# Two attention stages of a fused two-layer kernel: mask by matmul, one ring of exponentials, values a step later, and the segments of a turn in another order

## The chip, the cores and the metric

The kernel runs as one program on 1 core of one Trainium2 chip. The metric is the device time of that core in microseconds. Three runs took 2427.95, 2428.11 and 2430.07 us; the median is 2428.11.

## What is computed

Two layers over x (2 x 1024 tokens of 512), with a context of 2 x 2048 rows of 256. Each layer is a cross-attention block and a feed-forward block with residuals:

```
x = x + L0_xattn(layernorm(x), ctx)     # 16 heads of 32
x = x + L0_ffn(layernorm(x))            # one expert of eight, gelu, scaled by a router probability
x = x + L1_xattn(layernorm(x), ctx, ctx)
x = x + L1_ffn(layernorm(x))            # product of int8-quantised operands

# L0_xattn:
att  = q k^T * scale, causal mask;      y  = softmax(att) v      # own tokens, 1024 keys
attc = qc kc^T * scale;                 y += softmax(attc) vc    # context, 2048 keys
return y Wp + bp
# L1_xattn: softmax(q k^T * scale) v over the 2048 context keys, then Wo, bo
```

## The kernel before

The program is a chain of stages with a barrier between them: keys and values of the context (`ctx`), queries, keys and values of the tokens (`tok`), a short stage that works out one shift per query for the softmax (`shift_rows`, `sh0`), a check that normally does nothing (`exact_shifts`), the first attention stage (`att0`), the feed-forward stage (`ffn`), `sh1`, a second check, the second attention stage (`att1`) and the quantised product (`qnt`). Every engine's order is written out by hand; semaphores link them.

**The attention stage** (`attention`, lines 732 to 1048) handles four heads of one batch element at a time, as segments: a segment has its keys, values and queries in SBUF (`Segment`, line 697). A *turn* of `att0` is the causal segment `own` (1024 keys) and the context segment `ctx` (2048 keys) of the same four heads; there are 8 turns. A turn of `att1` is two context segments of different heads; there are 4 turns. Within a segment the queries come in two *chunks* of 512, and a chunk goes through its keys in *steps* of 128. A context chunk has 16 steps, an own chunk 4 or 8; the last four steps of an own chunk lie on the diagonal, and start `cut` columns further right (0, 128, 256, 384). So `att0` has 44 steps a turn, `att1` 64.

A step, for scores transposed as keys x queries:

- TensorE, line 877: 16 score matmuls (4 heads x 4 bands of 32 keys). The operands have 97 rows: three products of high and low halves, and a last row that carries the shift (a constant in the keys, the negated bound in the queries). They go to PSUM in two *units* of two heads each; there are 3 slots for units.
- ScalarE, line 963: one exponential over 128x1024 for each unit, into the SBUF tile `pt` (a ring of 5 steps). The first step of a chunk goes into the accumulator `acc` instead (`exps`, line 796).
- GpSimd, line 994: on a diagonal step, a select that sets what lies above the diagonal to zero, in the exponentials.
- TensorE, line 898: 4 value matmuls in f32 (8 instructions) into the PSUM bank `po`.
- VectorE, line 1023: `acc += pt`, one add for each half of the heads; for some steps TensorE sums over the keys directly into the bank `pden` instead (`PE_SUMS`, line 892).

At the end of a chunk, a fixed number of steps after it (the `LAG_` constants, applied by `over_turns`, line 805): TensorE sums `acc` over the keys into `pden` (line 907), ScalarE copies `po` and `pden` to SBUF (931, 936), VectorE takes the reciprocal of 128x512 in two halves (1029, 1034) and multiplies (1040). The segment that is last in a turn is `final`: its result is added to the other's (GpSimd, 979, `att0` only), split into a high f16 part (ScalarE, 948) and a low one (GpSimd, 986), and stored.

**TensorE's order** around step i is: the scores of the units 2i+3 and 2i+4, the values of step i, and where due the closing sum:

```
for i in range(S):
    for u in (2 * i + SLOTS, 2 * i + SLOTS + 1):
        ...
    values(n, i)
    after(i)
```

The scores of unit u wait for the exponential of unit u-3, whose slot they take. The scores of a turn's first step of a segment also wait until that segment's operands are loaded.

**Reloads.** SyncE waits until the values of a segment's last step are done (line 836), then issues the loads of that segment for the next turn: 18 transfers of 128 KB, the values (1 MB) and the shift row for a context segment, 12, 512 KB and the shift row for the own segment.

**In `shift_rows`** (line 346) VectorE multiplies squared norms of queries (128x1024, twice for each set) by a bound of the keys (line 370), ScalarE takes the root, VectorE scales it to f16 rows (373), and SyncE stores these (404). GpSimd fills the last row of the keys of both segments with a constant (395); SyncE first issues the loads of the first segment.

## Time and profile before

| | us |
|---|---|
| median of three runs | 2428.11 |
| the profiled execution, its own time | 2429.84 |
| its span, first to last instruction | 2428.0 |
| TensorE matmul busy | 2096.7 (86%) |
| VectorE busy | 1757.4 (72%) |
| ScalarE busy | 1425.3 (59%) |
| GpSimd busy | 410.0 (17%) |
| adds of exponentials, VectorE, line 1023 | 1038.5, 912 instructions |
| exponentials into `pt`, ScalarE, line 963 | 1013.2, 1120 instructions |
| reciprocals, VectorE, lines 1029 and 1034 | 83.7 and 81.7, 48 instructions each |
| selects on the diagonal into `pt`, GpSimd, line 994 | 55.2, 56 instructions |

The mean granted TensorE clock was 0.948 of full speed. Busy shares over the whole span mix stages with different bounds; the attention stages lie between about 453 and 1208 us and between 1757 and 2299 us of the span. Consecutive instructions of an engine overlap a little, so the distance from start to start is what one costs, not its length.

### The profile page before, as it was taken

What the parts mean: (1) busy time and instruction counts of PE and PEld (TensorE: products, weight loads), DVE (VectorE), ACT (ScalarE), POOL (GpSimd) and SP (SyncE); (2) the same over time, 40 slices, a digit from 0 to 9 for tenths busy, and PEclk for the clock granted to TensorE, in tenths of its full rate; (3) what the DMA queues carried; (4) which work ended last, traced back from release to release, by engine and by line L of the source; (5) the groups of instructions that cost most, each with busy time, mean ns of one, the idle gap of its engine ahead of it and who ended that gap; (6) DMA issues with size and microseconds to landing.
All of it is one profiled execution on the core that took longest, in us unless ns stands there. A gap on an engine that the chain in (4) does not pass through costs nothing. (4 is left out here: it accounts for less than half of the span.)

```text
span 2428.0 us, 52564 instructions
## 1 busy us (share of the span) xinstructions
PE 2096.7 (86%) x20204; PEld 844.8 (35%) x20204; DVE 1757.4 (72%) x1858; ACT 1425.3 (59%) x1697; POOL 410.0 (17%) x366
## 2 busy tenths in 40 slices
PE   6996998499898898899669999999299999999675
PEld 3443444133333233333234444444133333333233
DVE  4555553699999999999744333331589998999787
ACT  3222221498898898898632313131199998999621
POOL 2241322201201201111012111110300000000033
PEclk9998999699999999999879999999699999999887
DMA  4656322414214214212042101000422222220041
GB/s 157 205 188 204 124 104 104 104 28 102 69 34 102 67 37 102 58 45 67 12 146 104 53 18 52 17 28 7 102 49 67 67 67 68 67 67 11 26 162 69
DMA packets 159335, 191.76 MB, mean 79 GB/s; under 512 B 18968, under 2 KB 121368, under 8 KB 158072
## 3 DMA queue, kind: packets, MB, share of 16 engines
q1 hardware_dynamic: 159120, 188.69, 27.3%
q8 instruction: 160, 2.62, 0.5%
q14 instruction: 55, 0.45, 0.1%
HBM read 117.15 MB, written 71.50 MB: 78 GB/s over the span
## 5 line engine op out<-in xcount | busy, mean ns | idle before, releaser
L1023 DVE TENSOR_TENSOR att_acc<-att_acc,att_pt 128x1024 f32<-128x1024 f32 (+2 forms) x912 | 1038.5, 1212 | 69.1 <-PE att_po L898 43.5
L963 ACT ACTIVATE att_pt<-att_sc 128x1024 f32<-128x1024 f32 (+3 forms) x1120 | 1013.2, 1017 | 54.5 <-PE att_sc L877 43.0
L877 PE MATMUL att_sc<-keys_ctx_q,keys_ctx_k 97*32 97x512 f16 x8192 | 559.5, 382 | 37.8 <-ACT att_pt L963 23.7
L898 PE MATMUL att_po<-att_pt,keys_ctx_v 128*32 128x512 f32 x3840 | 497.1, 593 | 0.0
L877 PEld LDWEIGHTS att_sc<-keys_ctx_q,keys_ctx_k 97*32 97x32 f16 x8192 | 204.0, 96 | 504.5 <-issue 239.7
L898 PEld LDWEIGHTS att_po<-att_pt,keys_ctx_v 128*32 128x32 f32 x3840 | 115.8, 110 | 139.4 <-issue 60.2
L986 POOL TENSOR_TENSOR att_yl<-att_t_out,att_yh 128x512 f16<-128x512 f32 x32 | 46.3, 1448 | 533.9 <-ACT att_yh L948 533.9
L1465 DVE TENSOR_TENSOR ffn_htl<-ffn_h,ffn_hth 128x512 f16<-128x512 f32 x64 | 48.2, 761 | 101.3 <-POOL ffn_hth L1396 101.3
L877 PE MATMUL att_sc<-keys_own_q,keys_own_k 97*32 97x512 f16 (+3 forms) x1536 | 87.9, 334 | 32.6 <-ACT att_pt L963 18.4
L963 ACT ACTIVATE att_acc<-att_sc 128x1024 f32<-128x1024 f32 x96 | 99.4, 1048 | 24.1 <-PE att_sc L877 22.3
L979 POOL TENSOR_TENSOR att_t_out<-att_t_out,att_y_self 128x512 f32<-128x512 f32 x16 | 34.1, 2134 | 441.6 <-DVE att_t_out L1040 441.6
L892 PE MATMUL att_pden<-att_pt,const_ones 128*32 128x512 f32 x832 | 107.6, 593 | 0.0
L1470 DVE SCALAR_TENSOR_TENSOR ffn_tmp<-ffn_main,ffn_b 128x512 f32<-128x512 f32 x16 | 11.1, 692 | 130.4 <-PE ffn_main L156 130.4
L154 PE MATMUL ffn_main<-ffn_xth,ffn_w1h 128*128 128x512 f16 x256 | 99.8, 390 | 0.0
L154 PE MATMUL ffn_main<-ffn_w2h,ffn_hth 128*128 128x512 f16 x256 | 97.7, 382 | 2.0 <-DVE ffn_htl L1465 2.0
L156 PE MATMUL ffn_main<-ffn_xth,ffn_w1l 128*128 128x512 f16 x256 | 99.3, 388 | 0.0
L155 PE MATMUL ffn_main<-ffn_xtl,ffn_w1h 128*128 128x512 f16 x256 | 99.2, 388 | 0.0
L155 PE MATMUL ffn_main<-ffn_w2l,ffn_hth 128*128 128x512 f16 x256 | 97.8, 382 | 0.0
L156 PE MATMUL ffn_main<-ffn_w2h,ffn_htl 128*128 128x512 f16 x256 | 97.6, 381 | 0.0
L1332 ACT ACTIVATE ffn_h<-ffn_main,ffn_b 128x512 f32<-128x512 f32 x64 | 43.9, 687 | 90.7 <-PE ffn_main L156 84.2
L1396 POOL CAST ffn_hth<-ffn_h 128x512 f16<-128x512 f32 x64 | 47.0, 737 | 296.2 <-ACT ffn_h L1332 296.2
L314 POOL TENSOR_TENSOR ctx_sq<-ctx_kh 128x512 bf16<-128x512 f16 x64 | 65.5, 1039 | 136.8 <-ACT ctx_kh L303 136.3
(223 smaller groups left out, 2824.2 us busy)
## 6 DMA issues: line engine op xcount, KB each, us to landing
VC<-ctx_v SPq DMA_DIRECT2D x16, 1024.0 KB, 4.2
keys_ctx_k<-KH SPq DMA_DIRECT2D x128, 128.0 KB
keys_ctx_v<-VC SPq DMA_DIRECT2D x16, 1024.0 KB, 7.9
KH<-ctx_kh SPq DMA_DIRECT2D x16, 512.0 KB, 3.0
KL<-ctx_kl SPq DMA_DIRECT2D x16, 512.0 KB, 4.0
keys_ctx_q<-QH SPq DMA_DIRECT2D x64, 128.0 KB
keys_ctx_k<-KL SPq DMA_DIRECT2D x64, 128.0 KB
ffn_w<-in_L_ffn_W_dram SPq DMA_DIRECT2D x8, 1024.0 KB, 5.5
```

Of the source, the lines that this page charges most:

```text
L154: pe.matmul(out, lh(k), rh(k), start=k == 0, stop=False)
L155: pe.matmul(out, lh(k), rl(k), start=False, stop=False)
L156: mm = pe.matmul(out, ll(k), rh(k), start=False, stop=k == n - 1)
L314: pool.tensor_tensor(sq[:, z, j, :], kh[:, z, j, :], kh[:, z, j, :], ALU.mult).then_inc(sq_done, 1)
L877: mm = pe.matmul(sc[keys, 2 * (u % SLOTS) + h, cut:CH], seg.k[:, head, kt * P + band * D:kt * P + (band + 1) * D], seg.q[:, head, q0 + cut ...
L892: pe.matmul(pden[h * D:(h + 1) * D, :], const["ones"][:, 0:D], exps(i)[:, h, :], start=i == direct(chunk)[0], stop=False, skip_group_check ...
L898: mm = pe.matmul(po[part, cut:CH], seg.v[:, kt, part], exps(i)[:, h, cut:CH], start=first, stop=last, skip_group_check=True)
L963: act.activation(exps(i)[:, 2 * pair:2 * pair + 2, cut:CH], sc[:, 2 * (u % SLOTS):2 * (u % SLOTS) + 2, cut:CH], ACT.Exp, scale=EXP_SCALE). ...
L986: pool.tensor_tensor(yl[:, k, :], t_out[:, k, :], yh[:, k, :], ALU.subtract).then_inc(y_done, 1)
L1023: dve.tensor_tensor(a[:, heads, cut:CH], a[:, heads, cut:CH], p[:, heads, cut:CH], ALU.add).then_inc(add_done, 1)
L1396: pool.tensor_copy(ht[0][:, j, :], h32[:, j % 2, :]).then_inc(hh_done, 1)
L1465: dve.tensor_tensor(ht[1][:, j, :], h32[:, j % 2, :], ht[0][:, j, :], ALU.subtract).then_inc(hl_done, 1)
```

## The change

1. **Order of a turn.** In `att0` the context segment comes first and the causal one last; the causal one is now the `final` one.
2. **Mask.** Onto the scores of a diagonal step TensorE adds, by 16 more matmuls of 128 columns (bf16, an identity and a triangle of -1e13), a number that the exponential turns into 0. GpSimd's selects go. The two constants are made by GpSimd at the head of the `tok` stage.
3. **One ring.** All exponentials go into `pt`, 11 steps deep in `att0` and 8 in `att1` (5 before). The first add of a chunk reads two ring steps and writes `acc`; where its second step starts further right (own chunk of 4 steps), VectorE first copies 128 columns of each head.
4. **Values one step later.** The scores of the units 2i+5 and 2i+6 now stand before the values of step i, and the closing sum of a chunk before the values of the next chunk's first step. The direct sums are those of the steps 6, 11 and 15 (4, 9 and 14 before).
5. **Denominators.** Instead of ScalarE's copy and two reciprocals of 256 columns, VectorE transposes `pden` in blocks of 32x32 to SBUF, takes the reciprocal of one column in 32 (16 in all; the 32 rows of a head are equal), and a second transpose spreads it again.
6. **GpSimd's sum and low part** move to VectorE. GpSimd has nothing left in `attention`.
7. **Reloads** wait for two more steps of values.
8. **`shift_rows`.** The constant row comes by a DMA from a row of 512, at the head of SyncE's queue; the root goes to a tile of its own, and the maximum for the check is taken of the squares, ahead of the rows.

```diff
-PE_SUMS = (4, 9, 14)
+PE_SUMS = (6, 11, 15)
...
-LAG_MADE, LAG_COPIED, LAG_INVERTED, LAG_WHOLE, LAG_HIGH, LAG_LOW = 1, 3, 3, 4, 7, 8
+LAG_COPIED, LAG_TURNED, LAG_INVERTED, LAG_SPREAD, LAG_SCALED, LAG_WHOLE, LAG_HIGH, LAG_LOW = 1, 1, 2, 3, 4, 5, 9, 10
+LAG_LOADED = 2
+BELOW = -1e13
+BLOCK = 32
...
             @block.gpsimd
             def _(pool):
-                for seg in segments:
-                    pool.memset(seg.k[SROW:SK], SHIFT).then_inc(seg.row_set, 1)
-                    pool.wait_ge(seg.row_set, 1)
+                pool.memset(key_row[:], SHIFT).then_inc(key_row_set, 1)
 
             @block.sync
             def _(sp):
+                sp.wait_ge(key_row_set, 1)
+                for seg in segments:
+                    sp.dma_start(seg.k[SROW:SK].rearrange("r h (a n) -> r (h a) n", n=SHIFT_ROW),
+                                 key_row[:].to_broadcast([1, HPG * seg.kt * P // SHIFT_ROW, SHIFT_ROW])).then_inc(seg.row_set, 16)
                 segments[0].load_operands(sp, scr, segments[0].sub)
...
+        LEAD = SLOTS + 2
...
-            return pt[:, ringed.index(i) % depth] if i in ringed else acc[:, steps[i][1] % 2]
+            return pt[:, i % depth]
...
-                    wait_alone(sp, s.sp_passed, pv_done, turn * S + end)
+                    wait_alone(sp, s.sp_passed, pv_done, turn * S + end + LAG_LOADED)
...
+                        for band in range(P // D if masked else 0):
+                            keys = slice(band * D, (band + 1) * D)
+                            mm = pe.matmul(sc[keys, 2 * (u % SLOTS) + h, cut:cut + P], const["one_of"][:, keys], const["below"][:],
+                                           start=False, stop=True, skip_group_check=True)
...
-                    if masked:
-                        pe.wait_ge(mask_done, n * NM + masks(i))
...
-                        for u in (2 * i + SLOTS, 2 * i + SLOTS + 1):
+                        for u in (2 * i + LEAD, 2 * i + LEAD + 1):
...
+                        before(i)
                         values(n, i)
-                        after(i)
-
-                over_turns(pe, turn, [(denominators, LAG_MADE)])
+
+                over_turns(pe, turn, [(denominators, 0)])
...
-                over_turns(act, turn, [(copy_output, 0), (copy_denominators, LAG_COPIED), (high_part, LAG_HIGH)])
+                over_turns(act, turn, [(copy_output, LAG_COPIED), (high_part, LAG_HIGH)])
...
                     a, p = acc[:, chunk % 2], exps(i)
-                    if masked:
-                        dve.wait_ge(mask_done, n * NM + masks(i))
-                    if i == chunks[chunk][2] + 1:
-                        dve.wait_ge(pv_done, n * S + i + S)
+                    other = a
+                    if i == begin + 1:
+                        other = exps(begin)
+                        dve.wait_ge(den_done, DEN_START + n * NC + chunk - 1)
+                        if opened(chunk):
+                            dve.wait_ge(exp_done, n * U + 2 * begin + 2 + U)
+                            dve.tensor_copy(a[:, :, 0:cut], other[:, :, 0:cut]).then_inc(edge_done, 1)
...
-                        dve.tensor_tensor(a[:, heads, cut:CH], a[:, heads, cut:CH], p[:, heads, cut:CH], ALU.add).then_inc(add_done, 1)
+                        dve.tensor_tensor(a[:, heads, cut:CH], other[:, heads, cut:CH], p[:, heads, cut:CH], ALU.add).then_inc(add_done, 1)
+
+                def turn_denominators(n, c):
+
+                    dve.wait_ge(den_done, DEN_START + n * NC + c + 1)
+                    dve.transpose(den[:], pden[:]).then_inc(den_read, 1)
 
                 def invert(n, c):
-
                     dve.wait_ge(den_read, START + n * NC + c + 1)
-                    dve.wait_ge(fin_done, OUT_START + n * NC + c)
-                    dve.reciprocal(rcp[:, 0:CH // 2], den[:, c % 2, 0:CH // 2]).then_inc(rcp_done, 1)
+                    dve.reciprocal(inv[:], den[:].rearrange("p (k r) -> p k r", r=BLOCK)[:, :, 0]).then_inc(inv_done, 1)
+
+                def spread(n, c):
+
+                    dve.wait_ge(inv_done, n * NC + c + 1)
+                    dve.transpose(rcp[:].rearrange("p (k r) -> p k r", r=BLOCK),
+                                  inv[:].unsqueeze(2).to_broadcast([P, CH // BLOCK, BLOCK])).then_inc(rcp_done, 1)
...
-                over_turns(dve, turn, [(invert, LAG_INVERTED), (finish, LAG_INVERTED + 1)])
+                over_turns(dve, turn, [(turn_denominators, LAG_TURNED), (invert, LAG_INVERTED), (spread, LAG_SPREAD), (finish, LAG_SCALED),
+                                       (whole, LAG_WHOLE), (low_part, LAG_LOW)])
...
-            segments = [Segment(s, "own", T, own, True, False, 0, 1), Segment(s, "ctx", TC, ctx0, False, True, 0, 1)]
+            segments = [Segment(s, "ctx", TC, ctx0, False, False, 0, 1), Segment(s, "own", T, own, True, True, 0, 1)]
...
-            attention(nc, "att0", const, scr, segments, HG * B, 5)
+            attention(nc, "att0", const, scr, segments, HG * B, 11)
...
-            attention(nc, "att1", const, scr, segments, HG * B // 2, 5)
+            attention(nc, "att1", const, scr, segments, HG * B // 2, 8)
```

VectorE in the second attention stage, before: a whole chunk between two closings (last turn; the 24 adds are the halves of 12 steps).

```order
L1029 RECIPROCAL att_rcp<-att_den 128x256
L1034 RECIPROCAL att_rcp<-att_den 128x256
L1040 TENSOR_TENSOR att_t_out<-att_o,att_rcp 128x512
L1023 TENSOR_TENSOR att_acc<-att_acc,att_pt 128x1024 x24
L1029 RECIPROCAL att_rcp<-att_den 128x256
L1034 RECIPROCAL att_rcp<-att_den 128x256
L1040 TENSOR_TENSOR att_t_out<-att_o,att_rcp 128x512
```

The same place in the changed kernel (first turn), from the first add of a chunk on:

```order
L1014 TENSOR_TENSOR att_acc<-att_pt 128x1024 x2
L1019 STREAM_TRANSPOSE att_den<-att_pden 128x512
L1014 TENSOR_TENSOR att_acc<-att_acc,att_pt 128x1024 x2
L1023 RECIPROCAL att_inv<-att_den 128x16
L1014 TENSOR_TENSOR att_acc<-att_acc,att_pt 128x1024 x2
L1028 STREAM_TRANSPOSE att_rcp<-att_inv 128x512
L1014 TENSOR_TENSOR att_acc<-att_acc,att_pt 128x1024 x2
L1037 TENSOR_TENSOR att_t_out<-att_o,att_rcp 128x512
L1014 TENSOR_TENSOR att_acc<-att_acc,att_pt 128x1024 x10
L1052 TENSOR_TENSOR att_yl<-att_t_out,att_yh 128x512
L1014 TENSOR_TENSOR att_acc<-att_acc,att_pt 128x1024 x6
```

The closing is spread over the chunk in five short instructions, one a step; the low part has come to VectorE.

TensorE in the first attention stage, before, where the context's scores of a turn begin; `att0_mask_done` is counted up by GpSimd's selects, `keys0_ctx_loaded` by the transfers of the reload:

```order
L877 MATMUL att_sc<-keys_own_q,keys_own_k 32x128 [waits att0_exp_done]
L877 MATMUL att_sc<-keys_own_q,keys_own_k 32x128 x7
L868 ISA
L871 REGISTER_ALU [waits keys0_ctx_loaded]
L877 MATMUL att_sc<-keys_ctx_q,keys_ctx_k 32x512 [waits att0_exp_done]
L877 MATMUL att_sc<-keys_ctx_q,keys_ctx_k 32x512 x7
L887 REGISTER_ALU [waits att0_exp_done]
L898 MATMUL att_po<-att_pt,keys_own_v 32x256 [waits att0_mask_done]
L898 MATMUL att_po<-att_pt,keys_own_v 32x256 x3
```

In the changed kernel, where the context's scores of the next turn begin:

```order
L899 MATMUL att_sc<-keys_own_q,keys_own_k 32x128 [waits att0_exp_done]
L899 MATMUL att_sc<-keys_own_q,keys_own_k 32x128 x3
L903 MATMUL att_sc<-keys_below,keys_one_of 32x128 x4
L899 MATMUL att_sc<-keys_own_q,keys_own_k 32x128 x4
L903 MATMUL att_sc<-keys_below,keys_one_of 32x128 x4
L890 ISA
L893 ISA [waits keys0_ctx_loaded]
L899 MATMUL att_sc<-keys_ctx_q,keys_ctx_k 32x512 [waits att0_exp_done]
L899 MATMUL att_sc<-keys_ctx_q,keys_ctx_k 32x512 x7
L922 MATMUL att_po<-att_pt,keys_own_v 32x384 [waits att0_exp_done]
```

Behind the wait for the reload now stand the values of the last three steps of the own segment (384, 256 and 128 columns; before, the last two), and the wait for the masks is gone.

## Rows read from the trace of the kernel before

**Rows 1.** Timeline of VectorE, context segments: start us, us, engine, line, operation, x count, [idle before].

```profile
680.33 27.34 DVE L1023 TENSOR_TENSOR att_acc<-att_acc,att_pt 128x1024 f32<-128x1024 f32 x24
707.58 1.75 DVE L1029 RECIPROCAL att_rcp<-att_den 128x256 f32<-128x256 f32 x1
...
710.97 0.69 DVE L1040 TENSOR_TENSOR att_t_out<-att_o,att_rcp 128x512 f32<-128x512 f32 x1
...
1894.54 5.77 DVE L1023 TENSOR_TENSOR att_acc<-att_acc,att_pt 128x1024 f32<-128x1024 f32 x5 [1.04 <-PE att_po L898]
```

**Rows 2.** Timeline of GpSimd and of VectorE, second attention stage.

```profile
1874.28 2.23 POOL L986 TENSOR_TENSOR att_yl<-att_t_out,att_yh 128x512 f16<-128x512 f32 x1 [29.99 <-ACT att_yh L948]
...
1875.41 2.19 DVE L1023 TENSOR_TENSOR att_acc<-att_acc,att_pt 128x1024 f32<-128x1024 f32 x1
```

**Rows 3.** Timeline of TensorE, the second and third chunk of a context segment.

```profile
672.44 1.04 PE L877 MATMUL att_sc<-keys_ctx_q,keys_ctx_k 97*32 97x512 f16 x16
...
674.16 1.22 PE L877 MATMUL att_sc<-keys_ctx_q,keys_ctx_k 97*32 97x512 f16 x16
675.21 1.03 PE L892 MATMUL att_pden<-att_pt,const_ones 128*32 128x512 f32 x8
...
707.02 1.03 PE L892 MATMUL att_pden<-att_pt,const_ones 128*32 128x512 f32 x8
```

**Rows 4.** Timeline of ScalarE, start and end of the second attention stage.

```profile
1760.91 1.94 ACT L963 ACTIVATE att_acc<-att_sc 128x1024 f32<-128x1024 f32 x2
...
2270.07 0.64 ACT L948 ACTIVATE att_yh<-att_t_out 128x512 f16<-128x512 f32 x1
2270.59 15.01 ACT L963 ACTIVATE att_pt<-att_sc 128x1024 f32<-128x1024 f32 x16
```

**Rows 5.** Timeline of VectorE, end of the token stage: a copy out of PSUM.

```profile
420.53 0.68 DVE L684 COPY keys_q<-tok_norm 128x512 f32<-128x512 f32 x1
```

**Rows 6.** Timeline of SyncE: loads of the context segment, first attention stage, turns 1, 2, 7.

```profile
560.17 0.26 SPq L729 DMA_DIRECT2D keys_ctx_q<-M  x1
...
641.17 1.85 SPq L722 DMA_DIRECT2D keys_ctx_k<-KH  x4
...
1116.62 0.24 SPq L729 DMA_DIRECT2D keys_ctx_q<-M  x1
```

**Rows 7.** Timeline of TensorE, own segment of turn 2, first attention stage.

```profile
645.19 1.04 PE L907 MATMUL att_pden<-att_acc,const_ones 128*32 128x512 f32 x8
...
659.73 1.07 PE L898 MATMUL att_po<-att_pt,keys_own_v 128*32 128x512 f32 x8 [0.95 <-POOL att_pt L994]
...
663.13 0.30 PE L877 MATMUL att_sc<-keys_own_q,keys_own_k 97*32 97x128 f16 x8
663.25 0.61 PE L877 MATMUL att_sc<-keys_ctx_q,keys_ctx_k 97*32 97x512 f16 x8
```

**Rows 8.** Busy time in one microsecond: PE, PEld, DVE, ACT, POOL, PEclk, DMA share, GB/s.

```profile
657.00:658.00 1.00, 1.00 (x16) 0.31 (x12) 1.00 (x2) 1.00 (x2) 0.00 (x0) 1.00 0.63 229
```

**Rows 9.** Timelines of GpSimd, VectorE and SyncE, second shift stage.

```profile
1730.92 14.33 POOL L395 MEMSET keys_ctx_k<- 1x8192 f16 x2 [4.63 <-POOLq L1133]
...
1731.15 14.65 DVE L370 TENSOR_SCALAR keys_q<-keys_q,sh_kb 128x1024 f32<-128x1024 f32 x2
1747.78 1.23 DVE L373 TENSOR_SCALAR sh_rows<-keys_q 128x2048 f16<-128x2048 f32 x1 [1.98 <-ACT keys_q L390]
...
1749.03 1.57 SPq L404 DMA_DIRECT2D M<-sh_rows  x4
```

**Rows 10.** Timelines of ScalarE and GpSimd, ends of the two attention stages.

```profile
1179.55 13.17 ACT L963 ACTIVATE att_pt<-att_sc 128x1024 f32<-128x1024 f32 x14
...
1206.24 1.15 POOL L986 TENSOR_TENSOR att_yl<-att_t_out,att_yh 128x512 f16<-128x512 f32 x1 [0.74 <-ACT att_yh L948]
...
2297.51 1.15 POOL L986 TENSOR_TENSOR att_yl<-att_t_out,att_yh 128x512 f16<-128x512 f32 x1 [24.49 <-ACT att_yh L948]
```

**Rows 11.** Timeline of TensorE, end of the first attention stage.

```profile
1197.44 1.94 PE L907 MATMUL att_pden<-att_acc,const_ones 128*32 128x512 f32 x8 [3.61 <-DVE att_acc L1023]
```

More of the change, by code:

```diff
@@ L756, in attention @@
         U, NO = 2 * S, sum(c[0].final for c in chunks)
-        ringed = [i for i in range(S) if steps[i][5] != "none"]
-        assert len(ringed) % depth == 0 and NC % 2 == 0
+        assert S % depth == 0 and NC % 2 == 0
         SLOTS = 3
+        LEAD = SLOTS + 2
         DEN_START = 2
         OUT_START = 2
-        with_self = segments[0].causal
+        with_self = any(seg.causal for seg in segments)
         def added(step):
@@ L769, in added @@
             return sum(x[5] == "dve" for x in steps[:step + 1])
-        ND, NM = added(S - 1), sum(x[4] for x in steps)
-        masks = lambda step: sum(x[4] for x in steps[:step + 1])
+        ND = added(S - 1)
+        opened = lambda c: steps[chunks[c][2] + 1][3] > 0
+        NE = sum(opened(c) for c in range(NC))
         outs = lambda c: sum(x[0].final for x in chunks[:c + 1])
@@ L865, in scores @@
                     step, pair = steps[u // 2], u % 2
-                    seg, chunk, kt, cut = step[:4]
+                    seg, chunk, kt, cut, masked = step[:5]
                     if u // 2 == chunks[chunk][2] and chunks[chunk][1] == 0 and pair == 0:
@@ L903, in denominators @@
                     pe.wait_ge(add_done, 2 * (n * ND + added(chunks[c][3] - 1) + ND))
+                    if opened(c):
+                        pe.wait_ge(edge_done, n * NE + sum(opened(x) for x in range(c + 1)))
                     if not direct(c):
@@ L909, in denominators, with turn @@
                     mm.then_inc(den_done, 1)
-                def turn(n, first, last, after):
+                def turn(n, first, last, before):
                     if first:
-                        for u in range(SLOTS):
+                        for u in range(LEAD):
                             scores(n, u, first)
                     for i in range(S):
-                        for u in (2 * i + SLOTS, 2 * i + SLOTS + 1):
+                        for u in (2 * i + LEAD, 2 * i + LEAD + 1):
                             if u < U:
@@ L953, in turn @@
                         cut = steps[i][3]
[L954 to L961 removed]
+                        if pair == 0:
+                            act.wait_ge(pv_done, n * S + i - depth + 1 + S)
+                            if steps[i - depth][5] != "pe":
+                                act.wait_ge(add_done, 2 * (n * ND + consumed(i - depth) + ND))
                         act.wait_ge(qk_done, n * U + u + 1)
@@ L1040, in finish, with whole, low_part @@
                     dve.tensor_tensor(dst, o[:, c % 2, :], rcp[:], ALU.mult).then_inc(fin_done, 1)
+                def whole(n, c):
+                    seg, qc = chunks[c][:2]
+                    if with_self and seg.final:
+                        k = outs(c) - 1
+                        dve.wait_ge(fin_done, OUT_START + n * NC + c + 1)
+                        dve.tensor_tensor(t_out[:, k, :], t_out[:, k, :], y_self[:, qc, :], ALU.add).then_inc(y_full, 1)
+                def low_part(n, c):
+                    if not chunks[c][0].final:
+                        return
+                    k = outs(c) - 1
+                    dve.wait_ge(yh_done, n * NO + k + 1)
+                    dve.tensor_tensor(yl[:, k, :], t_out[:, k, :], yh[:, k, :], ALU.subtract).then_inc(y_done, 1)
```

92 lines of the change are left out of this document (35 added, 57 removed).

## Prediction

> **What bounds the kernel now.** I read the busy time by 50 us stretches first: the attention stages take half the span, and outside them the change touches only two short stages. Then one engine's timeline after another, in a stretch of the context segment. VectorE adds 24 half steps of a chunk in 27.34 us without a gap, 1.14 each [rows 1]. The two reciprocals and the multiplication behind it take 707.58 to 711.58, 4.0 us [rows 1]. It also waits 1.04 us for the values of the first step, because that step's exponentials lie in the accumulator [rows 1]. And it is slowed by GpSimd: the add that ran beside a GpSimd subtraction took 2.19 us instead of 1.22 [rows 2]. Sum: 32.4 us without that, up to 33.3 with it. The second attention stage needs (2285.6-1760.9)/16 = 32.8 us a chunk [rows 4]. So VectorE is the bound.
>
> The others are close behind. TensorE does a step (16 score and 8 value matmuls) in 1.73 us [rows 3], 0.86 for either half; a sum over keys has the values' shape, 0.86. A context chunk is 16 steps, 3 direct sums and one closing sum: 27.6+3.5 = 31.1 us. From the first direct sum of one chunk to that of the next it took 31.8 [rows 3], where it ran nearly without gaps. ScalarE issues an exponential every 15.01/16 = 0.94 us, a copy or the high part costs it 0.5 [rows 4]: 30.0+0.5+0.5 = 31.0 in the changed kernel, which drops the copy of the denominators.
>
> **The parts, first the VectorE ones.** Removed per chunk: 3.4 us of reciprocals, the 1.04 us wait, the slowing by GpSimd (it has no attention work left). Added: two 32x32 transposes of 128x512, a reciprocal of 16 columns, the low part, and in the first stage the sum with the self part. The trace has no transpose. Bounds: from below a copy of 128x512 out of PSUM, 0.68 [rows 5]; from above the reciprocal, 1.75 for 256 columns, so 3.4 for 512 [rows 1]. I take 0.65 spaced, because a transpose moves elements and divides nothing. The short reciprocal is under 0.2, the multiplication 0.62, low part and sum 0.7 each. A context chunk then is 27.3+1.3+0.2+0.6+0.7 = 30.1 us at most: VectorE falls behind TensorE's 31.1 and ScalarE's 31.0. Two nearly equal engines with three score slots between them won't reach either floor; I take 31.4, between the floor and the measured 31.8.
> The Trainium skill (DVE Microarchitecture Reference, section 3.8) says that the transpose array sustains one element per cycle and lane; an estimate from that page is 0.53 us for 512 columns plus a start. No row here shows it; the sum would stay, since VectorE is under the bound at either value.
> The lock behind the slowed add: in the trace both engines suffered, the GpSimd operation took 2.23 us [rows 2] against 1.15 alone [rows 10]. The Trainium skill (SBUF — State Buffer, "Who interferes with whom") calls the port pair an exclusive lock; by that rule a chunk would lose up to the whole 2.2 us and not 1.0. The sum stays, as that time is already off the new bound.
>
> **Second attention stage.** 16 chunks from 32.8 to 31.4 would be -22; one loop edge keeps about 1.5 us, so -21. Its reload of the second segment now starts two steps after the edge.
>
> **First attention stage.** A turn takes (1116.62-560.17)/6 = 92.7 us [rows 6]. TensorE's share now: two context chunks 62.8. Own segment: its 12 steps are worth 9 full ones, 15.5; one direct and two closing sums 2.6; the mask matmuls that replace GpSimd's selects: 16 of 128 columns in each of 8 steps. Eight score matmuls of 128 columns took 663.25-663.13 = 0.12 us [rows 7], so 0.24 a step, 1.9 a turn. That makes 20.0; the same section ran about 5% over such a sum before, so 21.0 (of 645.19 to 659.73, 13.6 without its wait, the matmuls account for 13.0 [rows 7]). The loop edge costs 1.4 as before, waits at chunk ends 0.8. In all 86.0. VectorE: context adds 54.6, own adds 14.4 (three full steps 6.8, twelve narrow halves 7.6 by their columns), four closings 8.4, two sums and low parts 2.6, the opening copy 0.4: 80.4. ScalarE: 61.0 for the context and some 19 for the own segment (9 steps' worth at 1.88, copies and high parts 2). Both lie under it.
> Now the reorder. The context operands (3.3 MB) are reloaded while the own segment runs. They are issued from 641.17 [rows 6], and the last stretch in which the queues are busy is the microsecond from 657, 63% busy [rows 8]: about 16.4 us, in which TensorE was not waiting, since its first context scores came at 663.25 [rows 7]. In the changed order the release comes two steps into the own segment, and the scores run one step further ahead. The stretch of before that answers to it is 645.19 to 659.73, 14.5 us [rows 7]; less the 0.95 wait for GpSimd and one closing sum (0.86), plus the scores of two short steps (0.55) and masks (1.0), 14.2. So TensorE waits 2.2 us at each of 7 turn ends, with the values of three steps queued behind the waiting scores and ScalarE and VectorE behind those. A turn: 86.0+2.3 = 88.3. Seven turns gain 4.4 (31), the last, without edge and reload, 6.7: -37.5. Bounds: no wait at all (-16 more), or the 16.4 us with nothing but TensorE's own 12.8 of work in the window (+10).
>
> **Shift stages.** VectorE's two products took 14.65 us beside GpSimd's 14.33 us memset [rows 9], at a price of about 0.6 each by the 1.23 for 2048 columns [rows 9]. The memset becomes two small transfers at the head of SyncE's queue, before 19 loads. Then the rows are ready some 12 us earlier, but their stores are issued behind those loads, which need 16.4 us from 1731: only 3.4 of the gain reaches the start of attention. In the first stage, with the 19 loads of the context now first instead of 13 of own, I count 2.3. Together -5.7.
>
> **Tails.** The first stage ends 1206.24+1.15-1192.7 = 14.7 us after its last exponential, the second 13.1 [rows 10]. Now: values and closing sum 1.1 to 2.7, four short VectorE operations 2.0, sum 0.7, high and low part 1.4, hand-overs 0.8: I take 7.3 and 7.1, with part of it at the lower clock [rows 11]. -7.4 and -6.0. SyncE's stores and the final stage stay.
>
> Sum: -21-37.5-5.7-7.4-6 = -77.6. The profiled execution took 2429.84 us (span 2428.0), 0.07% over the median of 2428.11, so no correction. **2352 us.** A change under 0.2% (5 us) I can't tell from none.
>
> **Rivals.**
> A, the forecast: TensorE and ScalarE bound, reload waited for, 2352. Chance 0.42, with its own range 2340 to 2364.
> B, the reload is hidden, or the chunks run at TensorE's 31.1: 2352-16 = 2336, with both 2326. Speaks for it that 2.2 us is a difference of two larger numbers. 0.22.
> C, the wait is longer and drops TensorE's clock. After 3.61 us of idleness a closing sum took 1.94 us instead of 1.03 [rows 11], the 1.2 GHz level. If three such blocks follow each wait, a turn end loses another 2.7 us: 2352+19 = 2371. The 2.2 us of mine are shorter. 0.17. The Trainium skill (TensorE: Matmul & The Clock Gate, "HAM oscillation") warns that waits for loads which come back every tile bring the slow level back each time; the row agrees on the level.
> D, a transpose costs about 1.8 us, like the half reciprocal. A context chunk is 32.4 and VectorE binds again: second stage -7, a first-stage turn 80.4+4*2*1.15 = 89.6, so -25; with shift stages and tails 2380. 0.11.
> E, slower than before: a transpose costs as much as the whole reciprocal, 3.4 us. Then a chunk is 35.6 (+45 over 16), a turn 80.4+22 = 102.4 (+77): 2430+45+77-19 = 2533. It turns slower at 2.3 us a transpose, where both stages together lose the 19 us of shift stages and tails. Against it: the operation does no division. 0.04.
> F, the change does nothing: something the rows don't show (say, the score slots) held 92.7 and 32.8 all along. Against it, 31.8 was reached while VectorE lagged [rows 3]. 0.02. The last 0.02 is for gains beyond B.
>
> **The numbers.** The range goes from B's lower end with some slack, 2320, to D with some, 2390; it leaves out E, F and the ends. Faster: A to D and the rest, 0.93; same 0.03 (F and part of D); slower 0.04.
>
> **What would show it.** VectorE: a row of stream transposes near 0.68 us (D from 1.3, E from 2.3), idle time behind it for the first time, no wait for the values. TensorE: 1.73 a step, direct sums of two context chunks about 31.4 apart. At each turn end of the first stage a wait for the loads of the context before its first scores, 2 us (B: none; C: over 3 and 2 us matmuls behind it). Context reloads 88 us apart. GpSimd: nothing in the attention stages. I am wrong if VectorE is still without gaps, or if TensorE waits for ScalarE through whole chunks.

## The result, and the profile after

The changed kernel takes 2389.64 us (median of four runs, 2387.77 to 2398.81); the kernel before, measured beside it, 2428.57. The ratio is 0.9844, 95% interval 0.983 to 0.9857. So it is faster, by 38.9 us where I had forecast 76. The profiled execution took 2390.7 us (span 2389.0).

Where they come from is read from the two profiled executions, stage by stage, mostly from SyncE's issues, whose places in the program are the same in both kernels:

| stretch | before | after | change | forecast |
|---|---|---|---|---|
| start to the first load of a shift row | 453.12 | 450.56 | -2.6 | -2.3 |
| from there to the stage's last store | 754.4 | 734.0 | -20.4 | -44.9 |
| token and feed-forward stage between | 523.5 | 521.5 | -2.0 | 0 |
| second shift stage | 25.65 | 23.19 | -2.5 | -3.4 |
| second attention stage, to its last store | 542.2 | 529.3 | -12.8 | -27 |
| final stage | 129.2 | 130.5 | +1.3 | 0 |

The short stages came out as forecast. Both attention stages gave about half, and the order of reading from here on is: is VectorE relieved; how long is a chunk; what happens between chunks.

VectorE's timeline in a context chunk of the first stage (the same columns as [rows 1]):

```profile
668.09 2.35 DVE L1014 TENSOR_TENSOR att_acc<-att_pt 128x1024 f32<-128x1024 f32 x2
670.89 0.72 DVE L1019 STREAM_TRANSPOSE att_den<-att_pden 128x512 f32<-128x512 f32 x1 [0.45 <-PE att_pden L933]
671.53 2.32 DVE L1014 TENSOR_TENSOR att_acc<-att_acc,att_pt 128x1024 f32<-128x1024 f32 x2
673.76 0.25 DVE L1023 RECIPROCAL att_inv<-att_den 128x16 f32<-128x16 f32 x1
...
676.14 0.70 DVE L1028 STREAM_TRANSPOSE att_rcp<-att_inv 128x512 f32<-128x512 f32 x1
676.76 2.32 DVE L1014 TENSOR_TENSOR att_acc<-att_acc,att_pt 128x1024 f32<-128x1024 f32 x2
```

From 670.89 to 671.53 a transpose takes 0.64 of VectorE's time, the narrow reciprocal 0.17. Against the reciprocals of [rows 1] that is 1.4 us in the place of 3.4. No values are waited for, and idle time stands in front of the first transpose. VectorE is no longer the bound.

TensorE's second direct sum in three successive chunks of the second stage:

```profile
1854.99 1.03 PE L916 MATMUL att_pden<-att_pt,const_ones 128*32 128x512 f32 x8
...
1887.37 1.03 PE L916 MATMUL att_pden<-att_pt,const_ones 128*32 128x512 f32 x8
...
1919.17 1.04 PE L916 MATMUL att_pden<-att_pt,const_ones 128*32 128x512 f32 x8
```

From the second to the third it is 31.8 us (the first pair, 32.4, contains a disturbance of 0.6). I had forecast 31.4. The old kernel's first stage already had 31.8 [rows 3]; in its second stage the same distance was 32.2. Who is late is in ScalarE's timeline of a first-stage chunk:

```profile
663.63 4.70 ACT L980 ACTIVATE att_pt<-att_sc 128x1024 f32<-128x1024 f32 x5
669.24 0.60 ACT L957 ACTIVATE att_o<-att_po 128x512 f32<-128x512 f32 x1 [0.91 <-PE att_po L922]
669.74 6.51 ACT L980 ACTIVATE att_pt<-att_sc 128x1024 f32<-128x1024 f32 x7
```

ScalarE waits 0.91 us for the values of the chunk's last step before it can copy the output. The values now come behind two more half steps of scores (`LEAD = SLOTS + 2`). Its 31.0 us of work and this wait (0.83 us in most chunks of the second stage) make up the chunk. GpSimd has no row in the stage.

TensorE at a turn end of the first stage, from the last own scores on:

```profile
717.57 0.25 PE L899 MATMUL att_sc<-keys_own_q,keys_own_k 97*32 97x128 f16 x4
717.62 0.25 PE L903 MATMUL att_sc<-keys_below,keys_one_of 128*32 128x128 bf16 x4
720.81 0.61 PE L899 MATMUL att_sc<-keys_ctx_q,keys_ctx_k 97*32 97x512 f16 x8 [2.93 <-DMA keys_ctx_q<-M]
721.24 1.46 PE L922 MATMUL att_po<-att_pt,keys_own_v 128*32 128x384 f32 x8
722.47 1.94 PE L899 MATMUL att_sc<-keys_ctx_q,keys_ctx_k 97*32 97x512 f16 x16
...
725.74 0.40 PE L922 MATMUL att_po<-att_pt,keys_own_v 128*32 128x128 f32 x8
728.85 1.90 PE L899 MATMUL att_sc<-keys_ctx_q,keys_ctx_k 97*32 97x512 f16 x16 [2.71 <-ACT att_pt L980]
730.53 1.93 PE L933 MATMUL att_pden<-att_acc,const_ones 128*32 128x512 f32 x8
732.23 1.93 PE L922 MATMUL att_po<-att_pt,keys_ctx_v 128*32 128x512 f32 x8
733.94 1.53 PE L899 MATMUL att_sc<-keys_ctx_q,keys_ctx_k 97*32 97x512 f16 x16
735.30 1.03 PE L922 MATMUL att_po<-att_pt,keys_ctx_v 128*32 128x512 f32 x8
```

There are two stops. The first, 2.93 us, is the wait for the context's reload; at the seven turn ends it is 2.9 to 3.4 us, where I had forecast 2.2. The second, 2.71, comes at the loop's back edge (1.4 to 2.8 us at the five edges; two rows name an exponential as its releaser, the other three only "issue"). Blocks that take 1.04 us elsewhere take 1.93 here. The busy time of the same stretch (PE, PEld, DVE, ACT, POOL, granted clock, DMA share, GB/s) shows the clock at the lower of its levels, 1.2 GHz, for much of it, and VectorE and ScalarE idle for half of the 20 us from 716 to 736:

```profile
716.00:720.00 4.00, 1.88 (x60) 1.08 (x52) 4.00 (x7) 1.26 (x3) 0.00 (x0) 1.00 1.06 295
720.00:724.00 4.00, 3.19 (x32) 1.27 (x36) 0.13 (x1) 1.42 (x2) 0.00 (x0) 0.66 0.06 22
724.00:728.00 4.00, 2.14 (x36) 0.94 (x28) 2.30 (x2) 4.00 (x6) 0.00 (x0) 0.91 0.02 4
728.00:732.00 4.00, 3.15 (x24) 1.05 (x28) 0.06 (x1) 2.42 (x3) 0.00 (x0) 0.51 0.02 4
732.00:736.00 4.00, 4.00 (x36) 1.19 (x32) 3.47 (x5) 0.94 (x2) 0.00 (x0) 0.63 0.02 4
736.00:740.00 4.00, 4.00 (x60) 1.57 (x56) 4.00 (x5) 4.00 (x6) 0.00 (x0) 1.00 0.43 128
```

This is the worst of the turn ends. In the 8 us behind the reload wait the granted clock was below 1.00 at five of the seven (0.61 to 0.79), behind the edge at this one alone.

SyncE's own shift loads give the length of a turn:

```profile
558.74 0.26 SPq L750 DMA_DIRECT2D keys_own_q<-M  x1
...
1106.61 0.24 SPq L750 DMA_DIRECT2D keys_own_q<-M  x1
```

Six turns in 547.87 us are 91.3 each; before it was 92.7 [rows 6], and the forecast was 88.3. The last of the six, which has the reload wait and no back edge in front of it (eight turns, of which six stand in the loop, make five back edges), took 89.4.

The second stage has one back edge (four turns, two of them in the loop), and it costs more there:

```profile
1995.54 0.61 PE L899 MATMUL att_sc<-keys_ctx_q,keys_ctx_k 97*32 97x512 f16 x6 [1.54 <-issue]
1998.62 1.46 PE L899 MATMUL att_sc<-keys_ctx_q,keys_ctx_k 97*32 97x512 f16 x10 [2.47 <-issue]
1999.56 2.23 PE L933 MATMUL att_pden<-att_acc,const_ones 128*32 128x512 f32 x8
2001.27 2.23 PE L922 MATMUL att_po<-att_pt,keys_ctx_v 128*32 128x512 f32 x8
```

The two chunks around it take 72.4 us (direct sums of TensorE at 1950.97 and 2023.39), where two undisturbed ones take 63.5: nine lost at one edge. The old kernel had nearly the same there, two stops and 72.4 us (direct sums at 1976.03 and 2048.40) where two undisturbed chunks take 64.5, eight lost:

```profile
2023.61 0.82 PE L877 MATMUL att_sc<-keys_ctx_q,keys_ctx_k 97*32 97x512 f16 x9 [1.43 <-issue]
2027.27 1.04 PE L877 MATMUL att_sc<-keys_ctx_q,keys_ctx_k 97*32 97x512 f16 x7 [2.84 <-issue]
```

The tails came out as forecast: 8.0 us from the first stage's last exponential to its last low part (forecast 7.3; [rows 10] give 14.7), and 7.1 in the second (7.1; 13.1).

### The profile page after: what moved, and what is told of

Read it like the earlier page. It is cut to its first block and busy times, and to the rows that moved or that the text cites. A ratio compares the mean times of both kernels' runs of the same rounds, so it can differ in the third digit from the quotient of the medians.

```text
span 2389.0 us, 54209 instructions
## 1 busy us (share of the span) xinstructions
PE 2104.7 (88%) x21228; PEld 871.9 (36%) x21228; DVE 1629.6 (68%) x1962; ACT 1395.2 (58%) x1649; POOL 244.3 (10%) x256
## 5 line engine op out<-in xcount | busy, mean ns | idle before, releaser
L980 ACT ACTIVATE att_pt<-att_sc 128x1024 f32<-128x1024 f32 (+1 forms) x1216 | 1096.7, 1033 | 78.4 <-PE att_sc L899 53.6
L1014 DVE TENSOR_TENSOR att_acc<-att_acc,att_pt 128x1024 f32<-128x1024 f32 (+3 forms) x816 | 891.4, 1154 | 2.1 <-ACT att_pt L980 2.1
L899 PE MATMUL att_sc<-keys_ctx_q,keys_ctx_k 97*32 97x512 f16 x8192 | 568.8, 389 | 82.5 <-DMA keys_ctx_q<-M 62.8
L922 PE MATMUL att_po<-att_pt,keys_ctx_v 128*32 128x512 f32 x4096 | 534.2, 596 | 0.0
L1014 DVE TENSOR_TENSOR att_acc<-att_pt 128x1024 f32<-128x1024 f32 (+1 forms) x96 | 109.2, 1177 | 117.3 <-ACT att_pt L980 117.2
L922 PEld LDWEIGHTS att_po<-att_pt,keys_ctx_v 128*32 128x32 f32 x4096 | 125.4, 111 | 156.2 <-issue 78.6
L1402 POOL TENSOR_TENSOR ffn_xa<-ffn_xa,ffn_bp 128x512 f32<-128x512 f32 x16 | 20.9, 1336 | 786.6 <-DMA ffn_b<-in_L_ffn_b_dram 786.2
L922 PE MATMUL att_po<-att_pt,keys_own_v 128*32 128x512 f32 (+3 forms) x768 | 82.9, 508 | 0.0
L343 DVE SCALAR_TENSOR_TENSOR ctx_kl<-ctx_ring,ctx_bcol_s,ctx_kh 128x512 f16<-128x512 f32 x64 | 46.9, 749 | 52.2 <-ACT ctx_kh L307 52.2
L698 DVE SCALAR_TENSOR_TENSOR tok_kl<-tok_ring,tok_bcol_s,tok_kh 128x512 f16<-128x512 f32 x48 | 35.4, 748 | 68.2 <-ACT tok_kh L637 68.2
```

Of the source, the lines that this page charges most:

```text
L343: dve.scalar_tensor_tensor(out=kl[:, z, j, :], in0=bank, scalar=bcol_s[:, z, j:j + 1], in1=kh[:, z, j, :], op0=ALU.add, op1=ALU.subtract). ...
L698: dve.scalar_tensor_tensor(out=kl[:, z, j, :], in0=bank, scalar=bcol_s[:, z, j:j + 1], in1=kh[:, z, j, :], op0=ALU.add, op1=ALU.subtract). ...
L899: mm = pe.matmul(sc[keys, 2 * (u % SLOTS) + h, cut:CH], seg.k[:, head, kt * P + band * D:kt * P + (band + 1) * D], seg.q[:, head, q0 + cut ...
L922: mm = pe.matmul(po[part, cut:CH], seg.v[:, kt, part], exps(i)[:, h, cut:CH], start=first, stop=last, skip_group_check=True)
L980: act.activation(exps(i)[:, 2 * pair:2 * pair + 2, cut:CH], sc[:, 2 * (u % SLOTS):2 * (u % SLOTS) + 2, cut:CH], ACT.Exp, scale=EXP_SCALE). ...
L1014: dve.tensor_tensor(a[:, heads, cut:CH], other[:, heads, cut:CH], p[:, heads, cut:CH], ALU.add).then_inc(add_done, 1)
```

## The experiments

All times are medians in us; each ratio is against the kernel before on the same chip, with its 95% interval. The experiments ran on several chips, where the kernel before took 2428.1 to 2431.0 us, so differences of 3 us between totals mean nothing. Turn and stage lengths are those of one profiled execution. The theory after the profile: **T1**, TensorE's two stops at a turn end, the reload's and the edge's, take back what VectorE's relief gave. T2 to T4 are its rivals, worded in the expectations. Each edit is made to the changed kernel unless said otherwise.

### The two stops: early_reload, no_edge, early_no_edge

The first loads keys and queries as soon as the last scores have read them:

```diff
-wait_alone(sp, s.sp_passed, pv_done, turn * S + end + LAG_LOADED)
-seg.load_operands(sp, scr, n)
+wait_alone(sp, s.sp_passed, qk_done, (turn - 1) * U + 2 * end)
+seg.load_keys(sp, scr, n)
 seg.load_shifts(sp, n)
+wait_alone(sp, s.sp_passed, pv_done, turn * S + end)
+seg.load_values(sp, scr, n)
```

(for a segment that ends inside the turn; the one that ends with it keeps the old wait). The second writes the turns out:

```diff
-with eng.Fori(1, turns - 1) as n:
+for n in range(1, turns - 1):
```

and the same for SyncE. The third has both.

> Change: keys and queries of the context are reloaded once the scores of its last step are done, its values once their last step is done (before: all of it two steps into the own segment). T1 (TensorE's stop for the reload and its stop at the loop edge together bring the clock down): the 2.9 us wait goes, the edge alone (2.7 us) does not lower the clock, a turn goes from 91.5 to about 84.5 us, total 2340. T2 (the edge alone lowers the clock): only the wait goes, 88 us a turn, total 2366. T3 (the wait alone lowers it): like T1, 2340. T4 (the transfers slow the engines wherever they lie): under 10 us gained.

> Change: the turns of both attention stages are written out one behind the other, without a loop. T1: the 2.7 us stop at the edge goes and the clock holds behind the reload wait of 2.9 us: six turns gain 6.3 each, the second stage 10, total 2342. T2: the same, 2342. T3: the clock falls behind the reload wait all the same, so only the edge stops go: six times 2.7 and 3 in the second stage, total 2370. T4 (the stop is the fetch of new code and straight code pays it too, spread out): no gain, 2390 or more.

> Change: both of the two above. T1, T2 and T3: a turn of 82 us with neither stop, clock at 1.00 throughout, total about 2320. If straight code stops just as often as the loop's edge does, it equals early_reload.

| kernel | total | ratio | turn, first stage | second stage |
|---|---|---|---|---|
| changed | 2389.6 | 0.9844 [0.983, 0.9857] | 91.3 | 529.3 |
| early_reload | 2372.7 | 0.9769 [0.9752, 0.9786] | 88.7 | 527.3 |
| no_edge | 2375.3 | 0.9778 [0.9761, 0.9796] | 90.2 | 519.1 |
| early_no_edge | 2349.9 | 0.9675 [0.9659, 0.9692] | 86.1 | 520.3 |

With both stops gone the changed kernel is 40 us faster. That it then stands at 2350, next to my 2352, is chance: my 2352 had some 27 us of stops in it, and I had expected 2320 of early_no_edge. One alone gives 17 or 14, less than 40 together. The turns show why. Without either a turn is 86.1; the edge alone makes it 88.7, the wait alone 90.2, both 91.3, less than their sum. Neither pure form of T1 to T3 held: each stop lowers the clock by itself. In early_reload the five edges of the first stage cost 2.9 to 3.1 us, and the granted clock in the 8 us behind them was 0.62 to 0.80 at all five; these rows of TensorE are of its second and its last edge:

```profile
723.43 1.40 PE L912 MATMUL att_sc<-keys_ctx_q,keys_ctx_k 97*32 97x512 f16 x16 [2.87 <-ACT att_pt L993]
...
991.06 1.90 PE L912 MATMUL att_sc<-keys_ctx_q,keys_ctx_k 97*32 97x512 f16 x16 [3.12 <-ACT att_pt L993]
```

In no_edge the wait is 2.9 to 4.0 us, and the clock fell behind five of the seven. Behind 3.03 the block took 0.61 as always and the clock stayed at 1.00, behind 3.12 the block took 1.05:

```profile
632.18 0.61 PE L899 MATMUL att_sc<-keys_ctx_q,keys_ctx_k 97*32 97x512 f16 x8 [3.03 <-DMA keys_ctx_q<-M]
...
720.64 1.05 PE L899 MATMUL att_sc<-keys_ctx_q,keys_ctx_k 97*32 97x512 f16 x8 [3.12 <-DMA keys_ctx_q<-M]
```

T4, that the transfers or straight code cost as much wherever they lie, is out: early_no_edge has both, and neither stop. In the second stage the edge is worth 529.3-519.1 = 10.2.

### Is the clock a cost of its own: filled_wait

Made to no_edge:

```diff
+pe.wait_ge(exp_done, n * U + slot_need(u))
+for j in range(48):
+    ...
+    pe.matmul(sc[keys, 2 * (u % SLOTS), :], own.k[:, 0, keys], own.q[:, 0, 0:CH], start=True, stop=True)
 pe.wait_ge(seg.loaded, (n + 1) * seg.loads)
```

> Change on top of no_edge (2375.3): at each turn end of the first stage TensorE does 48 score matmuls of no use, some 2.6 us at the 2.4 GHz level, into a slot that is overwritten, before it waits for the reload. The wait for the reload shrinks from 3.1 to 0.5 us and ends when it did. If the slow blocks behind the wait come from TensorE's standing idle: granted clock 1.00 in the 8 us behind it, a turn gains the 1 us by which no_edge lost more than its wait: 2368. If they come from something else (the transfers, the engines starting again): blocks as slow as before, 2375.

It took 2365.8, ratio 0.973 [0.9709, 0.9751], against 2375.3 of no_edge. TensorE at a turn end:

```profile
633.05 2.77 PE L896 MATMUL att_sc<-keys_own_q,keys_own_k 97*32 97x512 f16 x48 [0.50 <-ACT att_pt L987]
635.83 0.61 PE L906 MATMUL att_sc<-keys_ctx_q,keys_ctx_k 97*32 97x512 f16 x8
636.27 0.82 PE L929 MATMUL att_po<-att_pt,keys_own_v 128*32 128x384 f32 x8
```

The busy time of 8 us from the first real scores of the third turn end on (the columns as before), in no_edge and then in filled_wait:

```profile
720.64:728.64 8.00, 8.00 (x88) 3.13 (x92) 2.38 (x2) 5.19 (x7) 0.00 (x0) 0.63 0.00 1
...
724.65:732.65 8.00, 7.55 (x116) 2.84 (x120) 4.16 (x5) 7.25 (x9) 0.00 (x0) 1.00 0.00 0
```

Useless work in the wait makes the kernel 9.5 us faster. The real scores start no earlier (16.6 to 17.7 us after the first load of the reload is issued, in no_edge 16.4 to 17.5), but the granted clock behind them is 1.00 at all seven turn ends, and a turn is 88.75 (six in 532.5) instead of 90.2. So the slow blocks came from TensorE's standing idle, and they cost 1.4 us a turn on the average, above the wait itself.

### The order of the segments and the masks: own_first, no_mask, own_first_no_mask

```diff
-segments = [Segment(s, "ctx", ..., False, False, 0, 1), Segment(s, "own", ..., True, True, 0, 1)]
+segments = [Segment(s, "own", ..., True, False, 0, 1), Segment(s, "ctx", ..., False, True, 0, 1)]
```

no_mask sets `masked` to False in `scores`: that kernel leaves out the causal mask. own_first_no_mask has both edits.

> Change: the order of the segments is put back (own first, context last in a turn; the self part is kept and the sum is made with the context's output). In the ring of steps the order is the same, so the context is still reloaded behind the own segment; only the loop's edge moves, from behind the own segment to behind the context. If the order as such decides: the reload wait goes away, 84 to 86 us a turn, total 2350. If not: the reload wait of 3 us stays, the edge stop now falls apart from it, and each brings the clock down by itself, so a turn takes the sum of both, 92.8 instead of 91.3, total 2398.

> Change: the 64 mask matmuls of each step on the diagonal are left out (no causal mask, 1.9 us of TensorE a turn by my count). If the end of the reload is fixed by its 16 us, the own segment gets 1.9 shorter and the wait for the reload 1.9 longer (5 us instead of 3): total 2388. If TensorE's work is what a turn costs: 8 times 1.9, total 2374.

> Change: the old order as in own_first (2423.4) and no mask matmuls (the mask is left out). If the two stops of 2.4 and 2.6 us behind the loop edge in own_first come from code that is used up faster than it is fetched (short matmuls, and 64 more of them in each diagonal step): one stop of about 1.4 us is left, as in the kernel before, the clock holds there, and a turn falls from 98.8 by 5 to 7, total 2375. If the stops belong to the edge as such: a turn falls by the masks' 1.9 at most, total 2408.

| kernel | total | ratio | turn, first stage | first stage |
|---|---|---|---|---|
| changed | 2389.6 | 0.9844 [0.983, 0.9857] | 91.3 | 734.0 |
| own_first | 2423.4 | 0.9972 [0.996, 0.9984] | 98.8 | 774.1 |
| own_first_no_mask | 2390.5 | 0.9835 [0.9813, 0.9858] | 93.3 | 742.3 |
| no_mask | 2396.1 | 0.986 [0.9842, 0.9877] | 92.2 | 740.1 |

(In the old order the turn is the mean of the five that have a back edge, else of six.) With the masks in it the old order costs 34 us, more than I had put even on the worse outcome. TensorE behind the back edge of own_first:

```profile
632.92 0.29 PE L899 MATMUL att_sc<-keys_own_q,keys_own_k 97*32 97x256 f16 x4 [2.41 <-issue]
636.18 0.29 PE L903 MATMUL att_sc<-keys_below,keys_one_of 128*32 128x128 bf16 x3 [2.64 <-issue]
```

and without the masks:

```profile
629.48 0.51 PE L899 MATMUL att_sc<-keys_own_q,keys_own_k 97*32 97x256 f16 x16 [1.76 <-ACT att_pt L980]
```

Two stops of 2.3 to 3.2 us become one of 1.6 to 2.0, and the turn falls by 5.5, within the 5 to 7 expected (the total fell less far than I had put, to 2390 and not 2375). (A diagonal step has 16 mask matmuls; the 64 of the expectations is a slip.) Four of them take 0.06 us. Without the masks the two orders take nearly the same time, 742.3 and 740.1 us for the stage: what the reorder buys is only that the mask matmuls do not stand behind the edge. Why they make the stop longer there is not shown. Code that is used up faster than it arrives would fit, but the trace has no row for the fetch, and one observation speaks against it as the whole cause: the second stage has long context matmuls behind its edge and stops twice all the same.

In the new order the masks cost nothing, as the first case of my expectation said: without them the reload wait grew to 4.1 to 4.8 us (a row of 3.28 became 4.62 at the second turn end) and took the place of their work. Its 6 us above the changed kernel lie within reach of the two intervals, and I read nothing from them.

### The relief of VectorE: full_reciprocal

```diff
-dve.transpose(den[:], pden[:])
+dve.tensor_copy(den[:], pden[:])
...
-dve.transpose(rcp[...], inv[...])
+dve.reciprocal(rcp[:], den[:])
```

> Change: VectorE copies the denominators and inverts all 512 columns (3.5 us) where the changed kernel transposes, inverts 16 columns and transposes back: 2.8 us more of VectorE a chunk, all else as in the changed kernel. If VectorE was the bound of the kernel before and its relief is what the change brings: a context chunk goes from 31.8 to 33, the second stage loses 16 times 1.2, a turn of the first stage 2 to 5 us, total 2389.6+20+25 = 2435, at or above the kernel before. If the relief is not what counts: under 2400.

It took 2419.3, ratio 0.9951 [0.9936, 0.9966]: 30 us slower than the changed kernel. VectorE:

```profile
684.35 3.34 DVE L1028 RECIPROCAL att_rcp<-att_den 128x512 f32<-128x512 f32 x1
687.61 2.28 DVE L1014 TENSOR_TENSOR att_acc<-att_acc,att_pt 128x1024 f32<-128x1024 f32 x2
```

A chunk of the second stage goes from 31.8 to 32.3 (second direct sums at 1908.34 and 1940.66) in six of fifteen and stays in the others, and the stage goes from 529.3 to 537.9. The first stage goes from 734.0 to 753.7, a turn of it only from 91.3 to 92.5: half of its loss, 9.6 us, lies between the last loads of the own segment and the end, where no stop of TensorE hides VectorE's work. The result lies between my two cases: 2.6 us more work a chunk cost less than expected, since VectorE had spare time and the stops to lose it in. So the relief counts: without the transposes the change would be worth 12 us. These are not shares of the 39 us, though. Taking back the order alone costs 34, taking back the transposes alone 30, and together that is more than the whole.

### How far the scores run ahead: lead3, lead4, best4, copy_half

```diff
-LEAD = SLOTS + 2
+LEAD = SLOTS        (lead3; SLOTS + 1 in lead4 and, with early_no_edge, in best4)
```

copy_half is made to early_no_edge: ScalarE's `copy_output` is called behind the first exponential of the third step, not behind the second step.

> Change: one constant, the scores run 3 half steps ahead of the values as in the kernel before, not 5. If the later values are what brings the chunks down to TensorE's 31.1 us: a context chunk goes back to about 31.8, 0.6 us times 32 chunks, total 2410, with TensorE waiting for ScalarE in each step. If the relief of VectorE alone did it: total 2390 within 5 us. The reload wait shrinks by about half a step either way.

> Change: one constant, the scores run 4 half steps ahead of the values, not 5. In the changed kernel ScalarE waits 0.8 to 1.1 us in each chunk for the values of its last step before it can copy the output, and a context chunk takes 31.75 us. If that wait is what holds it above TensorE's 31.1: with the values half a step earlier the wait goes, a chunk takes 31.3, 32 chunks gain 14, the reload wait shrinks by half a step's scores (0.4 us a turn), total 2373. If TensorE's own gaps hold it (the three score slots): 31.75 to 32.0 as with 3 half steps, total 2382 as there. If the spare time of the lead is needed: over 2390.

> Change: early reload of keys and queries, turns written out, and the scores 4 half steps ahead. Beside early_no_edge (2349.9) this shows the lead alone, with neither stop. If ScalarE's wait for the values holds a chunk at 31.75: 2336. If the score slots do: 2350 or more.

> Change on top of early_no_edge (2349.9): ScalarE's copy of the output stands one exponential later (5 half steps behind the chunk's last instead of 4). If its wait for the values (0.8 us a chunk) is what holds a chunk at 31.75: the wait goes, TensorE waits some 0.3 us for the copy instead, a chunk takes 31.3, total 2338. If TensorE then waits the whole 0.8: 2350.

| kernel | total | ratio | chunk, second stage | turn |
|---|---|---|---|---|
| lead3 | 2382.6 | 0.9808 [0.9788, 0.9828] | 32.0 | 89.5 |
| lead4 | 2376.6 | 0.9784 [0.9767, 0.9801] | 31.5 | 90.8 |
| best4 | 2343.7 | 0.9652 [0.9637, 0.9667] | 31.6 | 85.7 |
| copy_half | 2341.4 | 0.9644 [0.9623, 0.9664] | 31.5 | 86.1 |

lead3 is 7 us faster than the changed kernel (the two intervals only just part) though its chunks are longer: the reload wait is 1.4 us instead of 3.2, because less of the own segment is done ahead (TensorE is busy for 14.3 us between the release and the first context scores, in the changed kernel for 13.0). Neither case of my expectation (2410, 2390) had that. So "values one step later" lost time as a part of this change. With 4 half steps ScalarE's wait goes (0.5 us in fifteen chunks of the second stage, where the changed kernel has 13) and a chunk is 31.5, where I had expected 31.3: about half of the expected gain came. copy_half reaches the same with 5. ScalarE there:

```profile
1857.04 3.81 ACT L993 ACTIVATE att_pt<-att_sc 128x1024 f32<-128x1024 f32 x4
1860.76 0.60 ACT L970 ACTIVATE att_o<-att_po 128x512 f32<-128x512 f32 x1
1861.25 1.94 ACT L993 ACTIVATE att_pt<-att_sc 128x1024 f32<-128x1024 f32 x2
1863.75 12.26 ACT L993 ACTIVATE att_pt<-att_sc 128x1024 f32<-128x1024 f32 x13 [0.56 <-PE att_sc L912]
```

No wait stands before the copy; 0.56 us stand behind it, for scores. The intervals of best4 and copy_half overlap each other and, at their edges, that of early_no_edge, so the 6 to 9 us of these two are less sure than the rest; the chunk times carry them. copy_half, 3.6% below the kernel before and 48 us below the changed one, is the best version of the study.

## Why the prediction was half right

**VectorE was the bound, and the change takes it off: right.** The transpose at 0.64 spaced (0.65 forecast), the narrow reciprocal at 0.17, no wait for values, GpSimd idle in the attention stages. full_reciprocal shows that the relief counts. Rivals D and E (a dearer transpose) are out, and F with them. The estimate from the Trainium skill (Vector Engine (DVE) Microarchitecture Reference, section 3.8), 0.53 us plus a start, agrees with the 0.64.

**The price of TensorE's stops, "one loop edge keeps about 1.5 us", "the loop edge costs 1.4 as before" and a wait of 2.2 at its bare length: the step that failed.** I added the stops at the length that the old trace showed or that I expected, and nothing for the slow matmuls behind them; that they lower the clock stood only in rival C.

- *Second stage.* The edge cost 10.2 us (no_edge) and not 1.5. I had misread the old trace: two chunks around its edge took 72.4 us and not 64.5, so some 8 us of the edge were already in the 32.8 us a chunk that I started from. An undisturbed chunk was 32.2, so chunks of 31.4 would have given 13 us and not 22.
- *First stage.* I had put 2.3 for each of seven waits and 1.4 for each of seven edges (there are five), 26 us. The stops cost 734.0-697.7 = 36.3. Alone, the five edges cost 716.5-697.7 = 18.8 (early_reload), the seven waits 726.4-697.7 = 28.7 (no_edge). In the old kernel the edges took 1.4 to 1.8 us, the clock stayed at 1.00 behind them, and TensorE had slack behind a late VectorE; now TensorE's time is the kernel's time. Why the edge's stop grew is open.

**The reload wait, 2.2: right in kind, short by one.** From release to landing it took 16.3 us (704.5 to 720.8), as forecast from [rows 6, 8]. TensorE had work for 13.3 of them and not 14.2, as the own segment has no small waits left. My range for it (0 to 3.6) held it. **Rival C** (a longer wait that lowers the clock) is the one that came true: over 3 us, with a lower clock and blocks of up to 1.9 us behind it at five of seven turn ends. It had 0.17. Its price of 2.7 a turn was too high; filled_wait measured 1.4. The Trainium skill (TensorE: Matmul & The Clock Gate, "HAM oscillation") had warned of waits that come back every tile; here they came back at each turn end, and the clock fell at five of the seven.

**The chunk, 31.4, and the own segment: too low, a second mis-sized term.** In the second stage a chunk took 31.7 to 31.8, some 5 us over the stage. I set it between a floor of 31.1 and the 31.8 of [rows 3], and counted ScalarE's work but not what it waits for. The later values delay the output's copy by 0.8 to 0.9 us in most chunks; copy_half and lead4, which take that wait away, reach 31.5. In the first stage a turn without stops takes 86.1 (early_no_edge), where I had 84.6 in all; TensorE is busy for 84.5 of it. How the 1.5 divides between chunks and own segment I did not measure.

**Together.** First stage: without stops I had 683.6 us (its 709.5, less seven waits of 2.3 and seven edges of 1.4), early_no_edge shows 697.7; the stops 36.3 instead of 26. That is 14 for chunks and own segments, 10 for the stops. Second stage: 5.4 for the chunks, 8.7 for the edge. These 38 are the miss, half of it the stops and half the work between them.

**The reorder, which I costed only by its reload wait: wrong.** It is worth 34 us against the same kernel in the old order, because of the masks (without them it is worth nothing). My sum had neither the cost nor the gain, and would have forecast the same for own_first. **Masks** at 1.9 us of TensorE are priced rightly (they take 0.12 a row of eight) and hidden by the reload.

**Shift stages and tails** came out within 1 us of their terms (-5.1 for -5.7; 6.7 and 6.0 for 7.4 and 6.0).

## What to carry to other kernels

When an engine is relieved, every wait that its lateness had hidden comes due: list the loads whose window shrinks and every stop of the next engine, at loop edges too, and price them with the clock's fall behind them. Read a loop's edge in the old trace by the distance between repeated instructions around it, not by the idle time of one row: here 1.4 us stood in the row and 8 us were lost. A mean over a stage holds its stops, and they do not go with the work. Start a reload when its last reader of that buffer is done, not when the last reader of any of its buffers is. A copy that an engine makes for another's result belongs where that result is ready, and must be moved when the result is.

## What the runs showed of the hardware

- The back edge of a loop of 44 or 64 steps stops TensorE for 1.3 to 3.2 us, in the second stage twice in a row (1.54 and 2.47), and with 16 mask matmuls a step behind it twice as well (2.41 and 2.64; one stop of 1.76 without them). Written out, the same turns show none, though the program is longer.
- Behind stops of about 3 us the granted clock mostly falls, and their length does not tell when: in no_edge it stayed at 1.00 behind 3.21 us and fell to 0.79 behind 2.94. Useless matmuls in the stop kept it at 1.00 at all seven turn ends and made the kernel 9.5 us faster.
- A 32x32 transpose of 128x512 f32, out of PSUM or from a broadcast of 16 columns, takes 0.70 to 0.72 us, as much as a copy [rows 5], and the reciprocal of the same 512 columns 3.34.
